# Odd units' scores kept in SBUF by a VectorE maximum, even units in two PSUM rooms, the bias on GpSimd

### What is the reference?

```python
for t in range(16):                          # sequences of 128 query tokens
    for h in range(16):                      # heads, 16 wide
        scores = q[t, :, h] @ k[:, h].T      # 128 x 2048
        row_max = scores.max(axis=1)
        counts = round(255 * exp(scale * (scores - row_max)))
        out[t, :, h] = counts @ v[:, h] / counts.sum(axis=1)
```

### Which lines change?

Even units' scores alternate between two PSUM rooms. Odd units have one room; VectorE reads it with one operation that adds a zero to each score, writes the sum to SBUF (`kept`, two buffers) and takes the maximum, which starts from the even unit's maximum. ScalarE's exp reads even units from PSUM and odd units from `kept`. GpSimd works out the bias. ScalarE copies the turned counts after both exps of a pair, and TensorE's program has a new order. Besides, `keep_busy` matmuls are added in `moe` and `mask_bit`.

```diff
@@ moe, tensor
+            keep_busy(nc, k, 0, 9 if first else 3)
             for i in range(NI + 2):
...
                         project(i)
+                        if i == 0:
+                            keep_busy(nc, k, 0, 14)
...
                         turn_tok(i)
+                        if i == 0:
+                            keep_busy(nc, k, 0, 2)
@@ attend3
-        S = k["psum"][:, 0:6, :].rearrange("p (u b) c -> p u (b c)", b=2)
+        SE = k["psum"][:, 0:4, :].rearrange("p (u b) c -> p u (b c)", b=2)
+        SO = k["psum"][:, 4:6, :].rearrange("p b c -> p (b c)")
...
+        zero = sb("zero", [P, 1])
+        kept = sb("kept", [P, 2, UK])
...
@@ gpsimd
+            def bias(n):
+                t, h = n // NH, n % NH
+                pool.wait_ge(s["kept"], n + 1)
+                nc.gpsimd.tensor_scalar(mx[:, t % 2, h, 2:3], mx[:, t % 2, h, 1:2], steps[:, 1, t, h:h + 1], LN255, ALU.mult, ALU.add).then_inc(s["bias"], 1)
@@ scalar
-                nc.scalar.activation(ex[:, u % 4], S[:, u % 3], ACT.Exp, bias=mx[:, t % 2, h, 4:5], scale=steps[:, 0, t, h:h + 1],
+                scores = kept[:, u // 2 % 2] if u % 2 else SE[:, u // 2 % 2]
+                nc.scalar.activation(ex[:, u % 4], scores, ACT.Exp, bias=mx[:, t % 2, h, 2:3], scale=steps[:, 0, t, h:h + 1],
...
                 exp(u)
-                if u >= 2:
-                    evacuate(u - 2)
                 exp(u + 1)
-            evacuate(NU - 2)
+                evacuate(u)
@@ vector
-                    nc.vector.tensor_reduce(mx[:, t % 2, h, 0:1], S[:, u % 3], X, ALU.max).then_inc(s["unit_max"], 1)
+                    nc.vector.tensor_reduce(best[:, 0:1], SE[:, u // 2 % 2], X, ALU.max).then_inc(s["even_max"], 1)
                 else:
-                    for b in range(2):
-                        dve.wait_ge(s["odd_scores"], u - u % 2 + b + 1)
-                        nc.vector.tensor_reduce(mx[:, t % 2, h, 1 + b:2 + b], S[:, u % 3, b * 512:(b + 1) * 512], X, ALU.max).then_inc(s["unit_max"], 1)
-
-            def bias(u):
...
-                nc.vector.tensor_reduce(mx[:, t % 2, h, 3:4], mx[:, t % 2, h, 0:3], X, ALU.max).then_inc(s["row_max"], 1)
-                dve.wait_ge(s["row_max"], u // 2 + 1)
-                nc.vector.tensor_scalar(mx[:, t % 2, h, 4:5], mx[:, t % 2, h, 3:4], steps[:, 1, t, h:h + 1], LN255, ALU.mult, ALU.add).then_inc(s["bias"], 1)
+                    dve.wait_ge(s["odd_scores"], u // 2 + 1)
+                    dve.wait_ge(s["even_max"], u // 2 + 1)
+                    if u >= 4:
+                        dve.wait_ge(s["exped"], u - 3)
+                    nc.vector.tensor_tensor_reduce(kept[:, u // 2 % 2], SO, zero[:].to_broadcast([P, UK]), 1.0, best[:, 0:1],
+                                                   ALU.add, ALU.max, best[:, 1:2]).then_inc(s["kept"], 1)
@@ tensor
-                if u >= 3:
-                    pe.wait_ge(s["exped"], u - 2)
+                if u % 2:
+                    if u >= 3:
+                        pe.wait_ge(s["kept"], u // 2)
+                elif u >= 4:
+                    pe.wait_ge(s["exped"], u - 3)
...
-            for u in range(NU + LAG + 1):
-                if u < NU:
-                    score(u)
-                if LAG <= u < NU + LAG:
-                    turn(u - LAG)
-                if u > LAG:
-                    attend(u - LAG - 1)
+            score(0)
+            for u in range(0, NU + 4, 2):
+                if u < NU:
+                    score(u + 1)
+                if u >= 4:
+                    turn(u - 3)
+                    attend(u - 4)
+                if u + 2 < NU:
+                    score(u + 2)
+                if 2 <= u < NU + 2:
+                    turn(u - 2)
+                if u >= 4:
+                    attend(u - 3)
@@ mask_bit, tensor
-                    keep_busy(nc, k, 6, 7)
+                    keep_busy(nc, k, 6, 14)
```

More of the change, by code:

```diff
@@ L2598, in attend3 @@
             weights_next q_loaded0 q_loaded1 o_stored0 o_stored1
-            even_scores odd_scores unit_max row_max bias exped turned evacuated
+            zeroed even_scores odd_scores even_max kept bias exped turned evacuated
             attended both row_recip probs_step scaled o_done""")
-        S = k["psum"][:, 0:6, :].rearrange("p (u b) c -> p u (b c)", b=2)
+        SE = k["psum"][:, 0:4, :].rearrange("p (u b) c -> p u (b c)", b=2)
+        SO = k["psum"][:, 4:6, :].rearrange("p b c -> p (b c)")
         TPW = k["psum"][:, 6, :]
@@ L2604, in attend3 @@
         O = k["psum"][:, 7, 0:D]
-        mx = sb("mx", [P, 2, NH, 6])
+        zero = sb("zero", [P, 1])
+        kept = sb("kept", [P, 2, UK])
+        mx = sb("mx", [P, 2, NH, 3])
         sums = sb("sums", [P, 2, 2, NH])
@@ L2642, in _ @@
         def _(pool):
-            clear_spent(nc, k)
+            nc.gpsimd.memset(zero[:], 0.0).then_inc(s["zeroed"], 1)
+            def bias(n):
+                t, h = n // NH, n % NH
+                pool.wait_ge(s["kept"], n + 1)
+                nc.gpsimd.tensor_scalar(mx[:, t % 2, h, 2:3], mx[:, t % 2, h, 1:2], steps[:, 1, t, h:h + 1], LN255, ALU.mult, ALU.add).then_inc(s["bias"], 1)
+            for n in range(NU // 2):
+                bias(n)
+                if n == 4:
+                    clear_spent(nc, k)
         @block.scalar
@@ L2661, in _ @@
                 exp(u)
-                if u >= 2:
-                    evacuate(u - 2)
                 exp(u + 1)
-            evacuate(NU - 2)
+                evacuate(u)
         @block.vector
         def _(dve):
+            dve.wait_ge(s["zeroed"], 1)
             def maximum(u):
                 t, h = u // UN, u % UN // 2
+                best = mx[:, t % 2, h]
                 if u % 2 == 0:
                     dve.wait_ge(s["even_scores"], u // 2 + 1)
-                    nc.vector.tensor_reduce(mx[:, t % 2, h, 0:1], S[:, u % 3], X, ALU.max).then_inc(s["unit_max"], 1)
+                    nc.vector.tensor_reduce(best[:, 0:1], SE[:, u // 2 % 2], X, ALU.max).then_inc(s["even_max"], 1)
                 else:
-                    for b in range(2):
-                        dve.wait_ge(s["odd_scores"], u - u % 2 + b + 1)
-                        nc.vector.tensor_reduce(mx[:, t % 2, h, 1 + b:2 + b], S[:, u % 3, b * 512:(b + 1) * 512], X, ALU.max).then_inc(s["unit_max"], 1)
-            def bias(u):
-                t, h = u // UN, u % UN // 2
-                dve.wait_ge(s["unit_max"], u // 2 * 3 + 3)
-                nc.vector.tensor_reduce(mx[:, t % 2, h, 3:4], mx[:, t % 2, h, 0:3], X, ALU.max).then_inc(s["row_max"], 1)
-                dve.wait_ge(s["row_max"], u // 2 + 1)
-                nc.vector.tensor_scalar(mx[:, t % 2, h, 4:5], mx[:, t % 2, h, 3:4], steps[:, 1, t, h:h + 1], LN255, ALU.mult, ALU.add).then_inc(s["bias"], 1)
+                    dve.wait_ge(s["odd_scores"], u // 2 + 1)
[4 more added lines that the diff above has]
+                                                   ALU.add, ALU.max, best[:, 1:2]).then_inc(s["kept"], 1)
             def evacuate(u):
@@ L2717, in _ @@
                 maximum(u + 1)
-                bias(u + 1)
                 if u >= 4:
@@ L2738, in score @@
                     pe.wait_ge(s[f"q_loaded{t % 2}"], t // 2 * 16)
-                if u >= 3:
-                    pe.wait_ge(s["exped"], u - 2)
+                if u % 2:
[3 more added lines that the diff above has]
+                    pe.wait_ge(s["exped"], u - 3)
                 for b in range(2):
                     c = (u % 2) * UC + 4 * b
-                    last = nc.tensor.matmul(S[:, u % 3, b * 512:(b + 1) * 512], qt[:, t % 2, h * P:(h + 1) * P],
+                    bank = SO if u % 2 else SE[:, u // 2 % 2]
+                    last = nc.tensor.matmul(bank[:, b * 512:(b + 1) * 512], qt[:, t % 2, h * P:(h + 1) * P],
                                             KT[:, c:c + 4, h // 2], start=True, stop=True)
[L2745 to L2748, removed]
+                last.then_inc(s["odd_scores" if u % 2 else "even_scores"], 1)
             def turn(u):
```

### Where does the old version spend its time?

One profiled execution on the slowest core, in us unless ns is written; L12 is line 12 of the kernel. 1 busy time (PEld: TensorE's weight loads), 2 busy tenths in 40 slices (PEclk: granted clock), 3 DMA queues, 4 the chain that ended last, 5 costly groups with the idle time before them and its releaser, 6 DMA issues. The chain is left out here.

```text
span 2971.5 us, 51879 instructions
## 1 busy us (share of the span) xinstructions
PE 2484.5 (84%) x19857; PEld 1665.4 (56%) x19865; DVE 2036.8 (69%) x4916; ACT 1698.3 (57%) x3295; POOL 530.8 (18%) x401
## 2 busy tenths in 40 slices
PE   6978999988999776897977677777777777789999
PEld 5646676765666444675655444444444444456666
DVE  6847667653343686665757899999999999943231
ACT  4635767653333464443434688888888888822232
POOL 2124343321221233222311300000000000011121
PEclk9989999998999777999999899999999999989999
DMA  3120000002000212101013300000000000000000
GB/s 138 39 77 8 11 8 19 6 4 79 22 22 11 93 36 72 30 28 41 29 54 103 111 9 14 10 9 9 16 16 9 14 10 9 3 27 22 11 11 11
DMA packets 58949, 92.89 MB, mean 31 GB/s; under 512 B 5440, under 2 KB 54608, under 8 KB 57680
## 3 DMA queue, kind: packets, MB, share of 16 engines
q1 hardware_dynamic: 58704, 89.57, 9.0%
HBM read 66.48 MB, written 23.07 MB: 30 GB/s over the span
## 5 line engine op out<-in xcount | busy, mean ns | idle before, releaser
L2653 ACT ACTIVATE attend_ex<-psum,attend_mx,queries_step 128x1024 uint16<-128x1024 f32 x512 | 618.4, 1208 | 122.8 <-DVE attend_mx L2684 122.8
L2755 PEld LDWEIGHTS psum<-ident_b,attend_ex 128*128 128x128 bf16 x4096 | 253.2, 100 | 399.6 <-issue 398.3
L2755 PE MATMUL psum<-ident_b,attend_ex 128*128 128x128 bf16 x4096 | 329.8, 226 | 150.4 <-DVE attend_pw L2688 120.3
L2743 PE MATMUL psum<-keys_turned,queries_ahead 96*128 96x512 bf16 x1024 | 328.4, 405 | 76.5 <-ACT attend_ex L2653 72.9
L1502 PE MATMUL psum<-arena,moe_tokT 128*128 128x512 f32 (+2 forms) x896 | 361.7, 549 | 2.7 <-DVE moe_h L1389 2.7
L2677 DVE TENSOR_REDUCE attend_mx<-psum 128x1 f32<-128x512 f32 x512 | 329.5, 685 | 26.6 <-PE psum L2743 8.7
L2673 DVE TENSOR_REDUCE attend_mx<-psum 128x1 f32<-128x1024 f32 x256 | 310.9, 1215 | 4.9 <-PE psum L2743 4.6
L1389 DVE TENSOR_TENSOR moe_h<-moe_sg,psum 128x512 f32<-128x512 f32 (+1 forms) x112 | 69.9, 625 | 265.7 <-PE psum L1502 258.6
L1502 PEld LDWEIGHTS psum<-arena,moe_tokT 128*128 128x128 f32 x896 | 166.6, 192 | 139.1 <-issue 121.3
L1236 ACT ACTIVATE moe_sg<-psum 128x512 f32<-128x512 f32 (+1 forms) x112 | 61.4, 548 | 291.6 <-PE psum L1502 287.3
L2765 PE MATMUL psum<-values,attend_pw 128*128 128x16 f16 x4096 | 180.9, 171 | 1.4 <-DVE attend_pw L2688 0.6
(11 more groups left out here) (453 smaller groups left out, 4848.3 us busy)
## 6 DMA issues: line engine op xcount, KB each, us to landing
residual<-stored_rows SPq DMA_DIRECT2D x48, 128.0 KB, 1.7
queries_turned<-queries_rows SPq DMA_DIRECT2D x16, 384.0 KB, 3.1
queries_ahead<-queries_turned SPq DMA_DIRECT2D x16, 384.0 KB, 3.3
arena<-in_moe SPq DMA_DIRECT2D x1, 5704.0 KB, 18.3
arena<-in_gqa SPq DMA_DIRECT2D x1, 5440.0 KB, 17.7
arena<-in_moe SPq DMA_DIRECT2D x1, 4360.0 KB, 13.3
xatt_ct<-in_ctx_T SPq DMA_DIRECT2D x32, 128.0 KB, 2.3
residual<-stored_rows SPq DMA_DIRECT2D x16, 256.0 KB, 2.1
```

What stands on the lines that cost most here:

```text
L2653: nc.scalar.activation(ex[:, u % 4], S[:, u % 3], ACT.Exp, bias=mx[:, t % 2, h, 4:5], scale=steps[:, 0, t, h:h + 1], accum_out=sums[:, t % ...
L2743: last = nc.tensor.matmul(S[:, u % 3, b * 512:(b + 1) * 512], qt[:, t % 2, h * P:(h + 1) * P], KT[:, c:c + 4, h // 2], start=True, stop=True)
L2755: last = nc.tensor.transpose(TP[:, c], counts[u % 4][:, c * P:(c + 1) * P], k["ident_b"][:])
```

### What were the times without the change?

| what | value |
|---|---|
| time, median of three | 2972.43 us |
| the profiled execution: time, span | 2973.31 us, 2971.5 us |
| granted clock over the span | 0.945 |
| 1670 to 2600 us (`attend3`): VectorE, ScalarE, TensorE, GpSimd busy | 880.29, 785.97, 705.66, 0.00 us |
| the same: granted clock | 0.95 |
| 983 to 1200 us (`mask_bit`): granted clock by stretch of 27 to 40 us | 0.67 to 0.87 |
| 2600 to 2640 us (start of the last `moe`): granted clock | 0.70 |

### Did it help?

The kernel now needs 2.8% less time.

The kernel takes 2893.85 us (median of 4 runs, 2887.53 to 2896.63); the kernel before took 2974.7 us in runs on the same chip. The ratio is 0.9724, with a 95% interval of 0.9703 to 0.9745: 81 us faster.

The account below looks back on a forecast made before the run. The prediction took VectorE to bound the last attention: pairs falling from about 3.62 to 3.25 us save 95 us, and extra matmuls lose about 3 us, giving 2880 us against 2974.7 before, with a range of 2855 to 2920.

Parts of the forecast that it names:

- 95 us saved in the last attention: Last attention: a pair of units falls from about 3.62 us to 3.25, 0.37 x 256 = 95 us saved.
- 3 us lost by the extra matmuls: Added idle matmuls: they fall largely into waits at low clock and were counted as a loss of about 3 us.
- VectorE sets the pace: Last attention before the change: VectorE's operations fill nearly all of 90 us, at about 3.62 us a pair.
- The new sum of VectorE: Last attention after the change: VectorE needs 1.214 + 1.29 + 0.680 = 3.19 us a pair, plus some 0.09 for row steps.
- The feared doubling of the slope: Combined operation at 1024 elements could take 2.13 + 0.08 us, the kernel about 3095 us; chance of slower 0.06.
- TensorE has its scores in time: Last attention: the odd room comes free before exp, so the odd scores come in time; no size given.
- The bias was hidden: GpSimd's bias lies between a VectorE operation and an exp over a microsecond later, so should cost no time.

Follow-up runs that it names:

- run 256: Not a follow-up run: the words say that the moved 0.21 us operation, the bias, is executed 256 times, once for each pair of units.

### Why was the prediction nearly right?

**Direction and size.** The prediction was 2880 us, with a range of 2855 to 2920; measured were 2893.85. It came from 95 us saved in the last attention and 3 us lost by the extra matmuls. Measured were 67 us in the attention and a gain of 11 us from the matmuls. The remaining 3 us of the traces' difference lie in code that was not changed. The two errors, 28 us too much and 14 too little, have opposite signs and partly cancelled: that is luck.

**The main cause.** The attention became faster because the change opened the closed loop that set its pace. Before, every even exp released the odd scores, which needed the PSUM room that it had read, these the odd maxima, these the bias, and the bias the next even exp: 3.54 us for a steady pair of units. Now VectorE frees the odd room by copying it to SBUF, even units have rooms of their own, and the bias lies off the path; a steady pair takes 3.32 us. That is 56 of the 67 us. The other 11 lie at the changes of sequence and go with TensorE's granted clock, which fell to half near all 15 of them before and near two after (0.95 and 0.99 over the attention); this was read from the traces and not tried. The gain of the steady pair takes both the rooms and a bias outside the loop. With the bias on GpSimd alone, in the old rooms, the kernel took 2987.0 us, 13 us more than before, though VectorE had less work. With the new rooms and the bias on VectorE behind the combined operation (the one that copies and takes the maximum) it took 2959.2 us, and the attention's mean interval stayed at 3.615 us against 3.628. With the bias on VectorE still, but behind its copy of the turned counts, it took 2904.2 us, with the same 3.32 us in a steady pair as the change itself. The rooms, the combined operation and the new orders of ScalarE's and TensorE's programs were not tried apart from each other.

**"VectorE sets the pace" was the wrong reason.** The prediction added up VectorE's operations, found them to fill 90 us almost wholly, and forecast the new time from what is left of them. The profile before fits that reading, since the old loop passed through the two odd maxima and the bias, while the even maximum and the copy just fitted into the rest. ScalarE's 11.7 us of waiting for the bias, which the prediction took for waiting behind a full VectorE, was a part of that loop. The kernel before with the bias alone moved to GpSimd shows the difference: by VectorE's sum it should have gained some 60 us, and it lost 13. The forecast still came near, because with the old loop open VectorE's own work lay just below the new pace (about 3.17 us against 3.32); nothing in the profile before showed that it would.

**The new sum of VectorE was well sized.** The combined operation was put at 1.21 and 0.08 us for its accumulator; it takes 1.283 and 0.083, and the second runs beside the next operation. The even maximum takes 1.222 us and the copy 0.685, 3.19 us for the three without overlaps, against 3.19 forecast. In a run where the odd scores came a little earlier, short pairs took 3.17 us. The feared doubling of the slope did not come: 1.11 ns an element.

**The step that failed in the sum is "TensorE has its scores in time".** The prediction let the odd scores come early because their room is free before exp. The room is free early, but TensorE's program issues the odd scores behind a turning (the transposing of counts) that waits for VectorE's copy. The combined operation waits 0.25 us a pair for them, some 0.13 of which it would spend anyway before it can start from the even maximum. The prediction put a pair at 3.25 us, sequence changes included; it is 3.366, and (3.366 - 3.25) x 255 = 30 us is about the difference between 95 forecast and 67 measured. Moving these scores ahead of one multiplication brought the mean pair to 3.316 us, under half of the way, and the kernel to 2884.9 us; moving them ahead of the turning too made the attention 7 us longer than the change's own (the kernel took 2905.4 us), because ScalarE's copy then came later. So the wait for the scores explains under half of the miss by itself. The steady pairs of these variants lie between 3.17 and 3.36 us, so other limits lie close below; which one holds the rest was read from the timeline (the even scores' own loop) and not tried.

**The bias was hidden, as forecast.** GpSimd takes 0.267 us for it and is done 1.5 us before the exp.

**The extra matmuls were mis-signed.** For the matmuls added in the expert stages and in `mask_bit` (feed-forward stages), whose results nobody reads, a loss of 3 us was forecast, though they fall largely into waits at low clock, and no reason was given for the size. Without them the changed kernel took 2905.1 us, 11 us more, of which 3.2 lie in the stretch with the first expert stage and 6.7 in `mask_bit`. The added matmuls raise the granted clock in `mask_bit` from 0.75 to 0.85 and in the first 22 us of the first expert stage from 0.77 to 1.00, and the work on the path behind them runs faster: the first eight matmuls of the expert layers took 6.03 us before and take 3.68. The Trainium skill, page "TensorE: Matmul & The Clock Gate", section "Part 1: The HAM clock gate (the "warmup" mystery)", states that the array runs at one of two clocks, 1.2 or 2.4 GHz, by how busy it has been; the traces agree as far as they go, since stretches of the attention are granted 0.50 or 1.00, those eight matmuls took 1.6 times as long without the added ones, and the clock of a stretch rises with the matmuls put ahead of it.

### What carries over to other kernels?

An engine that is almost full need not be what sets the pace: follow one steady period around from an instruction to its next instance, by releases, and see whether the waits close into a loop as long as the period. Here an instruction taken out of that loop was worth its whole length though it stayed on the same engine (55 us for moving one 0.21 us operation, run 256 times, behind a copy), and one taken off a full engine but left in the loop was worth nothing (the bias on GpSimd alone: 13 us slower). A group of matmuls moved forward in TensorE's program delays what then stands behind it (the odd scores, moved ahead of the turning, made the attention 7 us longer), so before moving one, add up the loops that pass through its neighbours too.

### What was not expected of the hardware?

On VectorE an operation that waits by a semaphore for the one just before it started 0.03 to 0.04 us after that one's end (the bias's two steps before: 2003.42 + 0.16, then 2003.61), the combined operation 0.13 us after the even maximum at the earliest; independent ones started up to 0.08 us before the end (the copy at 2003.74, before the bias step's end at 2003.82). A wait on the neighbour so cost about 0.12 us or more. Exp reads 1024 scores from SBUF in 1.235 us and from PSUM in 1.211, so the move to SBUF itself brought ScalarE nothing. Matmuls whose results nobody reads, 11 at the start of one stage, 17 at that of another and 7 more in each of the later steps of a third, shortened a kernel of 2.9 ms by 11 us.
